# A fused transformer kernel: the place of the two small fills in the last step of an attention group

### Which function is being tuned?

```python
xn = _layernorm(x, axis=-1)
x = x + _L0_attn_ref(xn, ...) + _L0_ffn_ref(xn, ...)
# _L0_attn_ref: 16 heads of 8 channels
scores = jnp.einsum('bhqd,bhkd->bhqk', q, k) * scale
scores = scores - slopes * rel
scores = jnp.where(causal_mask, jnp.finfo(scores.dtype).min, scores)
weights = jax.nn.softmax(scores, axis=-1)
out = jnp.einsum('bhqk,bhkd->bhqd', weights, v)
```

### What was edited?

In the last step of every group the order was: last tile, fifth fill, the work in `m[4]` (with the outputs' transposes), sixth fill. It becomes: fifth fill, last tile, sixth fill, the work in `m[4]`. The fifth and sixth fills are the two smallest (`FILL_PLAN` entries `(1, (0, 1))` and `(0, (0, 1))`). The first four steps stay. The list is used by all engines, so VectorE's reductions and ScalarE's work follow the same new order.

```diff
             steps = []
-            for i in range(5):
+            for i in range(4):
 
                 steps += b[i:i + 1] + f[i:i + 1] + v[i:i + 1] + m[i]
-            return steps + f[5:]
+
+            return steps + f[4:5] + b[4:5] + f[5:6] + m[4]
```

### What does the profiler show before the change?

How to read it: one execution, slowest core, us unless ns; L and a number is a source line. 1 busy time by engine, 2 the same in 40 slices (tenths; PEclk the granted TensorE clock), 3 DMA queues, 4 the chain that set the end, 5 groups by cost and what they waited for, 6 DMA issues and landing times. The chain is left out here.

```text
span 1610.7 us, 32690 instructions
## 1 busy us (share of the span) xinstructions
PE 1422.9 (88%) x10442; PEld 882.4 (55%) x10442; DVE 1233.5 (77%) x3600; ACT 922.3 (57%) x1837; POOL 826.3 (51%) x1261
## 2 busy tenths in 40 slices
PE   0379899999999999999993997999997998999996
PEld 0355344444434433444431447888886447888885
DVE  7984777777777788778763685888886786888886
ACT  8863666666666676666663564444442664444442
POOL 0020433333334343433331688888873689887873
PEclk9999999999999999999996998999998998999998
DMA  3020122111111111111103100000001000000001
GB/s 125 0 77 8 47 55 54 53 51 48 46 36 50 53 51 36 52 53 47 48 8 85 64 27 8 1 1 2 1 13 35 8 1 1 1 2 1 1 9 45
DMA packets 70319, 52.53 MB, mean 33 GB/s; under 512 B 10049, under 2 KB 68673, under 8 KB 69826
## 3 DMA queue, kind: packets, MB, share of 16 engines
q1 hardware_dynamic: 70210, 51.18, 11.5%
HBM read 17.06 MB, written 8.39 MB: 16 GB/s over the span
## 5 line engine op out<-in xcount | busy, mean ns | idle before, releaser
L714 ACT ACTIVATE p_sb<-tile_ps 128x1024 f32<-128x1024 f32 x320 | 326.9, 1022 | 143.5 <-PE tile_ps L1221 143.4
L545 POOL TENSOR_SCALAR_AFFINE_SELECT p_sb<-p_sb 128x256 f32<-128x256 f32 (+1 forms) x448 | 192.4, 445 | 411.0 <-ACT p_sb L714 410.6
L986 DVE CUSTOM_DVE_ANT_0 fill_ps<-fill_ps,mask_bf 128x512 f32<-128x512 f32 (+1 forms) x512 | 309.1, 648 | 56.4 <-PE fill_ps L1186 54.6
L1921 PE MATMUL z_ps<-fold,dft 128*128 128x128 f32 x1536 | 189.0, 281 | 15.9 <-POOL fold L1516 15.9
L1238 PE MATMUL o_ps<-p_sb,v_aug 128*32 128x512 f32 (+3 forms) x2048 | 192.3, 449 | 1.1 <-POOL p_sb L545 1.1
L1921 PEld LDWEIGHTS z_ps<-fold,dft 128*128 128x128 f32 x1536 | 183.1, 198 | 17.9 <-POOL fold L1516 14.2
L980 DVE TENSOR_REDUCE mx<-fill_ps 128x4 f32<-128x1024 f32 (+1 forms) x128 | 122.2, 955 | 35.1 <-PE fill_ps L1191 34.0
L1221 PE MATMUL tile_ps<-qs,ks 64*128 64x512 bf16 (+3 forms) x1024 | 125.5, 303 | 20.0 <-ACT p_sb L714 18.5
L1523 POOL TENSOR_TENSOR yb<-yT,bias_y 128x512 f32<-128x512 f32 x64 | 84.8, 1325 | 111.6 <-DVE yT L1808 111.6
L1186 PE MATMUL fill_ps<-ks,qs 62*128 62x512 bf16 (+3 forms) x1024 | 133.7, 299 | 3.9 <-DMA ks<-parts 3.3
L1935 PE MATMUL w_ps<-wout,yg 128*128 128x256 f32 x512 | 134.2, 407 | 0.1
(11 more groups left out here) (202 smaller groups left out, 2854.8 us busy)
## 6 DMA issues: line engine op xcount, KB each, us to landing
qs<-parts SPq DMA_DIRECT2D x96, 128.0 KB, 2.5
ks<-parts SPq DMA_DIRECT2D x96, 128.0 KB, 2.5
x_sb<-in_x SPq DMA_DIRECT2D x16, 256.0 KB, 2.8
x_scratch<-x SPq DMA_DIRECT2D x16, 256.0 KB, 2.3
qs<-mrow SPq DMA_DIRECT2D x128, 4.0 KB
xin<-x_scratch SPq DMA_DIRECT2D x16, 128.0 KB, 2.2
xin<-x_scratch SPq DMA_DIRECT2D x32, 64.0 KB, 2.1
out<-res SPq DMA_DIRECT2D x16, 128.0 KB, 1.9
```

What stands on the lines that cost most here:

```text
L545: last = nc.gpsimd.affine_select(out=blk, in_=blk, compare_op=ALU.is_ge, fill=0.0, base=0, pattern=[[0, 4 if i == 4 else 2], [way, P]], ch ...
L714: nc.scalar.activation(p_sb[:, k % 2, i], tile_ps[:, :, :], ACT.Exp).then_inc(exped, 1)
L986: last = nc.vector.tensor_tensor_reduce(src, src, mask_bf[:, qb % 2, S - width:S], 1.0, LOWEST, ALU.add, ALU.max, mx[:, g % 2, 2 * b + pr, ...
L1921: last = mm(z_ps[cur][:, col * P:(col + 1) * P], dft[:, block_, :], src, start=i == 0, stop=i == len(terms) - 1)
```

### How long did it take before?

| | before |
|---|---|
| median of 3 runs | 1611.54 us (1610.11 to 1611.98) |
| the profiled execution, its own time | 1612.57 us |
| its span | 1610.7 us |
| granted TensorE clock, mean over the span | 0.971 |
| TensorE matmul busy | 1422.9 us (88%) |
| VectorE busy | 1233.5 us (77%) |
| ScalarE busy | 922.3 us (57%) |
| GpSimd busy | 826.3 us (51%) |

### Faster or slower?

The kernel now needs 0.65% more time.

The changed kernel takes 1622.65 us (median of 6 runs, 1620.2 to 1624.97) against 1611.14 us (6 runs, 1610.11 to 1612.31) for the kernel before: a ratio of 1.0065, 95% interval 1.005 to 1.0081. It is slower by 11.5 us. The profiled execution took 1621.52 us, its span is 1619.7 us at a granted clock of 0.972 (1610.7 us at 0.971 before), so the clock has no part in it.

The account below looks back on a forecast made before the run. TensorE was taken to bound the attention stage; group ends of 0 + 0 + 0.4 + 0.6 = 1.0 us a slot gave 15 us at most over slots 1 to 15, 11 us after a little won back: 1622.5 us, range 1609 to 1630.

Parts of the forecast that it names:

- the last step of the sum: Whole kernel: from 15 us at most down to 11 us, with a little won back at the first two groups' ends.
- TensorE bounds the stage: Attention stage: TensorE busy 9 tenths or more in most slices, in program order; the change pays only where it idles.
- The first and second groups' ends: Ends of a slot's first two groups: about nothing gained, despite 0.84 us idle; TensorE waits at the value product instead.
- The third group's end: Fill of 0.63 us against 0.35 us of slack, less 0.1 us hand-over: costs 0.35 to 0.4 us.
- The fourth group's end: Next group's first exponential stands behind four normalisations on ScalarE; all 0.63 us goes through, about 0.6 us.
- The term for a slot: Sum over a slot's four group ends: 0 + 0 + 0.4 + 0.6 = 1.0 us lost.
- The 4 us won back: First two groups' ends: a little won back, taking the loss from 15 us at most to 11 us.
- The way to the other side: Idle time ahead of last tile and transposes truly recovered, 0.6 us net a slot: 1602 us; faster given 0.14.

### Why was the prediction right?

The prediction said 1622.5 us, in a range of 1609 to 1630; 1622.65 us was measured (ratio 1.0065, 1.005 to 1.0081). The mechanism held; that the number came within 0.2 us is in part luck, as the last step of the sum shows below.

A few words for what follows. Attention runs in slots, one a sequence, each with four groups. A "fill" is a product made only for the row maxima, which VectorE takes. A "tile" is a score product from which ScalarE makes exponentials and in which GpSimd then clears the masked part. A "value product" multiplies the masked tiles by the values.

The main cause of the slowdown: the last score tile of a group is made one small fill (0.65 us) later, at the ends of a slot's third and fourth groups, where TensorE had no idle time to put the fill into; the tile's exponential and mask come later by as much, and the next group's first value product, which waits for all five masked tiles, is late. Moving the fill alone cost all of it (1622.93 us). Letting the value products wait only for the tiles they read took 12.7 us off the changed kernel (1609.93 us); with that finer wait in both kernels the change costs 2.5 us in place of 11.5. So some nine of 11.5 us pass through the wait for the masks. What is left shows in the trace as TensorE waiting for ScalarE's exponentials, 0.25 us ahead of a group's first tile and 0.63 ahead of the second one after a fourth group.

Point by point:

- *TensorE bounds the stage, and a reordering pays only where it idles.* Held. Its busy time stayed (1422.9 and 1419.5 us) and only waits moved. The Trainium skill, "TensorE: Matmul & The Clock Gate", section "Step-by-step: what each phase is for", says that matmuls stay in program order. The traces agree: at the end of a third group the fifth fill starts at 612.14 us, the last tile at 612.79, the sixth fill at 613.02 and the transposes at 613.46, in the new order of the list, and behind the tile that waited until 614.31 the next fill starts only at 614.53.
- *The first and second groups' ends give nothing, although TensorE idled 0.84 us ahead of the first one's last tile.* Held nearly. With the change in these two groups alone the kernel took 1608.98 us against 1610.80, 0.1% less (0.9976 to 0.9999). The 0.84 us were not slack in the schedule but one of several waits in parallel: in the changed kernel they reappear as 0.19, 0.46 and 0.17 us ahead of the tile, the sixth fill and the value product. The prediction had TensorE wait at the value product, where only the 0.17 us are. The 0.46 us for VectorE, which has to reduce the fourth fill first, were not foreseen. They added no time: a steady slot takes 43.62 us with the change in these two groups, against 43.69.
- *The third group's end costs 0.35 to 0.4 us: a fill of 0.63 us against 0.35 us of slack, less 0.1 us of hand-over from GpSimd to TensorE.* Held: 13.24 - 12.89 = 0.35 us a slot. The terms came out a little otherwise: the fill delays the tile by 0.65 us, and the value product started 0.05 us after the mask ended, so 0.65 - (0.35 - 0.05) = 0.35.
- *The fourth group's end costs about 0.6 us.* Held: 10.28 - 9.90 = 0.38 us up to the transpose of the row maxima, and 0.61 - 0.34 = 0.27 us more ahead of the second tile, as the exponential of the tile ahead of it stands behind four normalisations on ScalarE. With the change in the last two groups alone the kernel took 1622.95 us, the whole cost.
- *About 1.0 us a slot, 15 us at most, 11 us with a little won back.* The term for a slot held: 44.63 - 43.69 = 0.94 us. The 4 us won back did not come as said, and no row stood behind their size. In the profiled executions the stretch from the first transpose of row maxima to the last grew from 701.9 to 713.5 us; 1.1 us less ahead of it and 1.5 us less behind it leave the 9.0 us between the two spans. Fourteen steady slots make 13.2 us. The stretch grew by less, as in the kernel before one group held a wait of 1.38 us for a DMA and was 1.56 us longer than its like, and the changed kernel's trace has no such wait. The 1.5 us behind the stretch are not shown to be the change's doing: that part takes between 773.5 and 776.0 us in the eight traces, and what sets it was not traced. The gain was put at the first two groups' ends, and there the steady slot shows only 43.69 - 43.62 = 0.07 us, 1 us over all slots. Another 1.1 us are in the first sequence's slot: there the sixth fill now stands ahead of a long Fourier product, and the first transpose of row maxima starts at 132.22 us in place of 133.29. In all four kernels in which that fill stands there it starts between 132.2 and 132.6, in the four others between 133.2 and 133.8.
- *A path not named in it:* the next group's first tile waits 0.25 us for the last exponential, since the tiles have a single PSUM buffer. It lies side by side with the late mask, so it added nothing to the sum; it is part of what is left once the wait for the masks is split. The Trainium skill, "Perfetto Trace Analysis", section "Optimization Strategy", says that a gap repeated on the engine that should be saturated can mean there isn't room for the next tile. The trace has such gaps, 65 short waits for ScalarE ahead of the tiles in 600 us, against 14 before. A second buffer was not tried, so that room is what lacked is not shown.
- *The way to the other side,* 1602 us with the idle time truly recovered because the mask has more slack in most slots, did not come about. The mask had the same slack in every steady slot: but for one group that waited for a DMA, the lengths of like groups in the steady part of the kernel before agree within 0.15 us from slot to slot.

### What carries over to other kernels?

Idle time ahead of an instruction is worth filling only if nothing behind it waits for the same chain; follow the chain (here tile, exponential, mask, value product) to the next place where the bound engine needs its result, and compare the slack there (0.30 us at the third group's end) with the delay that the filler adds (0.65 us). Here the filler cost time at the two ends where the chain's first member, the tile, had been issued without a wait: put it in the places that idle and leave the others, as the kernel with the change in two groups did. A wait for more than the instruction reads, here for five masked tiles where two are read, turns a small delay into lost time; while it has slack it costs nothing and hardly shows in a trace. The steady slots took 43.7 us with the wide wait and with the split one.

### What did the runs show that was not expected?

Splitting the wait for the masks, so that each value product waits only for the tiles it reads, took 4.1 us off the kernel before (0.9976, 0.9964 to 0.9988), though the steady slots stayed at 43.7 us. 1.07 us of it was a wait in the last slot, where no other work covers the chain. In the profiled execution of the kernel before a single fill also waited 1.38 us for a DMA of the stacked keys, and its group took 11.46 us in place of 9.90. The trace with the split wait has no wait there, and this makes 1.6 of the 3.5 us between the two spans (1610.7 and 1607.2 us). Another 0.8 us are in the last slot ahead of that 1.07 us wait: in the kernel before the granted clock was 0.50 (1.2 of 2.4 GHz) from 841.0 to 842.5 us, behind waits of 0.34, 0.55 and 0.77 us, and a value product of 1.06 us took 1.62; from the last transpose of row maxima to the score tile behind that product are 8.68 us, with the split wait 7.85. Whether the unprofiled executions have the wait for the DMA and this fall of the clock, no run shows, so how much of the 4.1 us is the split's doing stays open.
